# Input products of a state-space scan in two halves, one of them ahead of the scan before

## The diff under test

States 0 to 5 stay as they are. From state 6 on, `b_select` signals after each of its two matmuls, and the product is made in two instructions of 512 columns, each with its own wait and signal. The first half of state n + 1 is issued ahead of the scan of state n, and its second half after that scan.

```diff
+        HALVED = 6
@@ b_select
                 ins = E.matmul(PS[:, b_bank(n) + h, :], w, a, start=True, stop=True)
-            ins.then_inc(b_full, 1)
+                if n >= HALVED:
+                    ins.then_inc(b_full, 1)
+            if n < HALVED:
+                ins.then_inc(b_full, 1)
@@
+        def halves_to(n, h):
+
+            return n + 1 if n < HALVED else HALVED + 2 * (n - HALVED) + h + 1
+
+        def half_product(eng, n, h):
+
+            eng.wait_ge(b_full, halves_to(n, h))
+            half = PS[:, b_bank(n) + h, :]
+            V.tensor_tensor(half, dtu[:, span(h)], half, ALU.mult).then_inc(bu_done, 1)
+
         def scan(eng, n):
 
             eng.wait_ge(da_done, n + 2)
-            eng.wait_ge(bu_done, n + 1)
+            eng.wait_ge(bu_done, halves_to(n, 1))
@@ l2_dve
             for n in range(1, NS):
-                products(eng, n)
+                if n < HALVED:
+                    products(eng, n)
+                else:
+                    half_product(eng, n, 1)
+                if HALVED <= n + 1 < NS:
+                    half_product(eng, n + 1, 0)
                 scan(eng, n)
```

## The computation

```python
dt = softplus(...)                  # per position and channel
A = -exp(A_log)
def step(h, inp):
    dt_t, B_t, C_t, u_t = inp
    dA = exp(dt_t[:, :, None] * A)
    h = dA * h + dt_t[:, :, None] * B_t[:, None, :] * u_t[:, :, None]
    y = einsum('bdn,bn->bd', h, C_t)
    return (h, y)
```

## Baseline

| | |
|---|---|
| measured time, median of 3 | 191.22 us (190.97 to 191.67) |
| time of the profiled execution | 190.8 us |
| span of its slowest core | 188.8 us |
| VectorE busy | 144.7 us (77%) |
| TensorE busy | 166.1 us (88%) |
| 15 scans of 128x1024 | 34.3 us, 2287 ns each |
| 16 products of 128x1024 | 19.3 us, 1208 ns each |

### Its profile

How to read it: one execution, slowest core, us unless ns; L and a number is a source line. 1 busy time by engine, 2 the same in 40 slices (tenths; PEclk the granted TensorE clock), 3 DMA queues, 4 the chain that set the end, 5 groups by cost and what they waited for, 6 DMA issues and landing times. The chain is left out here.

```text
span 188.8 us, 3112 instructions; the slowest of 8 cores (186.2 to 188.8 us)
## 1 busy us (share of the span) xinstructions
PE 166.1 (88%) x1171; PEld 80.2 (42%) x1180; DVE 144.7 (77%) x229; ACT 106.3 (56%) x195; POOL 85.1 (45%) x62
## 2 busy tenths in 40 slices
PE   7679999899999999998999999997567579999891
PEld 2233445122222223787457634554335346446440
DVE  1784899799997999857643299999999999953711
ACT  2000666789466889544057889996655645802230
POOL 1000019999998762000204700899667567500010
PEclk9996999999999999999999999999999999999999
DMA  5993000000000000000030003200000000000002
GB/s 148 285 272 123 3 0 5 0 0 5 0 0 0 3 0 0 3 0 5 0 111 2 5 14 97 56 0 0 0 3 0 0 0 0 0 3 0 0 0 56
DMA packets 2478, 5.67 MB, mean 30 GB/s; under 512 B 416, under 2 KB 672, under 8 KB 2464
## 3 DMA queue, kind: packets, MB, share of 16 engines
q1 hardware_dynamic: 2384, 5.35, 10.1%
q10 hardware_dynamic: 80, 0.13, 0.2%
HBM read 4.43 MB, written 0.26 MB: 25 GB/s over the span
## 5 line engine op out<-in xcount | busy, mean ns | idle before, releaser
L1744 POOL TENSOR_TENSOR hc<-hS,cs 128x1024 f32<-128x1024 f32 x15 | 35.3, 2365 | 20.5 <-ACT cs L1650 10.2
L712 POOL TENSOR_TENSOR uS<-eS,vS 128x1024 f32<-128x1024 f32 x14 | 27.1, 1968 | 26.3 <-DVE uS L1006 26.3
L1735 DVE TENSOR_TENSOR_SCAN hS<-da,PS 128x1024 f32<-128x1024 f32 x15 | 34.3, 2287 | 1.4
L1650 ACT ACTIVATE cs<-PS 128x1024 f32<-128x1024 f32 x15 | 15.4, 1026 | 12.8 <-PE PS L1501 12.6
L1016 DVE TENSOR_TENSOR on<-PS,rden 128x1024 f32<-128x1024 f32 x16 | 19.4, 1213 | 2.1 <-PE PS L938 1.3
L1025 DVE STREAM_TRANSPOSE oT<-on 128x1024 f32<-128x1024 f32 x16 | 19.9, 1246 | 0.6
L1727 DVE TENSOR_TENSOR PS<-dtu,PS 128x1024 f32<-128x1024 f32 x16 | 19.3, 1208 | 0.0
L410 PE MATMUL PS<-sel 128*128 128x512 bf16 x61 | 17.1, 380 | 0.6 <-issue 0.2
L1643 ACT ACTIVATE da<-dt,An 128x1024 f32<-128x1024 f32 x15 | 17.1, 1141 | 0.0
L804 ACT ACTIVATE uS<-uS 64x1024 f32<-64x1024 f32 x16 | 16.4, 1053 | 0.6
L938 PE MATMUL PS<-uS,taps 128*32 128x512 f32 x128 | 15.4, 598 | 1.0 <-POOL uS L712 0.7
(11 more groups left out here) (319 smaller groups left out, 270.2 us busy)
## 6 DMA issues: line engine op xcount, KB each, us to landing
x<-in_x SPq DMA_DIRECT2D x3, 512.0 KB, 6.5
x<-in_x SPq DMA_DIRECT2D x2, 256.0 KB, 7.8
cst<-in_consts SPq DMA_DIRECT2D x1, 512.0 KB, 10.2
rope<-in_rope SPq DMA_DIRECT2D x1, 512.0 KB, 3.6
pb<-in_pack_b SPq DMA_DIRECT2D x1, 414.0 KB, 9.4
taps<-in_band SPq DMA_DIRECT2D x1, 256.0 KB, 9.1
sel<-in_select SPq DMA_DIRECT2D x1, 256.0 KB, 10.2
stack<-xhi SPq DMA_DIRECT2D x4, 64.0 KB, 2.0
```

The source lines that it names most:

```text
L712: G.tensor_tensor(*weighted(k, hh), ALU.mult).then_inc(u_pool, 1)
L1735: V.tensor_tensor_scan(hS[:, n % RING, :], da[:, n % RING, :], banks(b_bank(n)), 0.0, ALU.mult, ALU.add).then_inc(scan_done, 1)
L1744: G.tensor_tensor(hc[:, n % HC_RING, :], hS[:, n % RING, :], cs[:, n % CS_RING, :], ALU.mult).then_inc(hc_done, 1)
```

## A guess before measuring

VectorE was taken to bound the scan stage; nine shorter steps and two nearly cancelling edges gave 0.98 us, TensorE's refill cut this to some 0.6 us, and 0.8 us was taken: 190.4 us, 8 in 10 between 189.8 and 191.3 us.

## Timing with the edit

| | before | after |
|---|---|---|
| median of 11 runs | 191.22 us (190.22 to 192.26) | 190.14 us (188.64 to 190.83) |
| time of the profiled execution | 190.8 us | 190.4 us |
| span of the slowest core | 188.8 us | 188.6 us |
| first dtu to first xr on VectorE | 60.29 us | 59.06 us |

What follows compares the result with a forecast made beforehand.

Steps and rivals of the forecast that it cites:

- The likeliest class: Whole kernel time: within 0.5% of before, chance 0.60; faster by over 0.5% had 0.33, slower by over 0.5% 0.07.
- VectorE as the bound: Scan stage: VectorE alone sets the pace, 3.50 us per state without idle time; TensorE, ScalarE and GpSimd wait for the scan.
- The step of 3.40 us: Scan stage, nine states: two halves at 0.60 us plus 2.20 us for the scan, 0.10 us less per state.
- counter-term: Early half waits for TensorE's bank refill, ready 0.55 us after the scan's end; step about 3.44 us, saving some 0.6 us.
- the 0.09 us: Between a product's end and its own scan: the signal's time, to be hidden by an independent half product.
- The edges: Edge states nearly cancel: state 5 takes on a half product, about 0.44 us more; state 15 loses one, 0.52 us less.
- The opposite side: Every half pays full latency and signal, 0.78 us; nine states lose 2.3 us, time 193.6 us; slower by over 0.5%: 0.07.

## Afterwards

### Why the prediction was right, and where its terms were off

The prediction was 190.4 us, with a range from 189.8 to 191.3 us; 190.14 us was measured, at a ratio of 0.9937 (0.9909 to 0.9964). Direction and mechanism held. For the time as a whole this is not a sharp test: the gain of 0.8 us that was forecast lies within what the ratio's interval allows, 0.7 to 1.7 us. The likeliest class that it named, a time within 0.5%, was probably missed by little: the ratio says 0.63% faster, with an interval from 0.36% to 0.91%. The scan stage, from the first multiplication dt*u to the first one by silu(z) on VectorE, is the sharp test: its gain was 1.23 us, and two terms of the sum were taken too dear.

**The main cause.** VectorE sets the pace of the scan stage, and before the change it lost time at one edge in every state: the scan reads what the instruction directly ahead of it writes. A whole product held VectorE for 1.30 us when its own scan followed, and for 1.12 us when something independent followed. With an independent half ahead of the scan those 0.18 us are hidden; two halves instead of one product cost about 0.06 us. Net, a state takes 3.37 us and not 3.50 us, and the stage of 16 states 59.06 us and not 60.29 us. With everything as in the changed kernel, but with each scan waiting for the early half also, the stage was 60.88 us and the kernel took 0.26% more than before the change (interval 0.02% to 0.51%). So the hidden wait is the gain.

**VectorE as the bound: right.** It was predicted that VectorE alone sets the pace and that the other engines wait for the scan. In the trace after, TensorE and GpSimd still wait for it, 8.6 and 8.5 us in this stage, ScalarE waits 11.5 us for TensorE, and VectorE waits for no other engine.

**The step of 3.40 us (two halves at 0.60 us, scan 2.20 us): right in kind, 0.03 us too long.** The half's price was read from an instruction with both inputs in SBUF, two of which took 1.29 us together. The halves in PSUM took 1.26 to 1.27 us together, and lasted 0.68 us, not 0.69 us, each; from the first one's start to the scan's start it was 1.18 us. Over nine states that is 0.2 us, and it is most of the 0.25 us by which the sum without the counter-term below, 0.98 us, fell short of 1.23 us.

**What was hidden was named too small.** The prediction spoke of the 0.09 us between the product's end and the start of its scan. But an independent instruction starts some 0.09 us before its predecessor has ended, so a dependent one loses both: 1.30 - 1.12 = 0.18 us. The sum didn't suffer, as it was made from distances between starts.

**The counter-term, a step bound at 3.44 us by TensorE's refill: wrong.** The early half was said to be ready for VectorE 0.55 us after the scan's end, with VectorE free at 0.51 us. This rested on 0.1 us from a matmul's end to the product that waits for it, read from a multi-matmul sum whose single ends were only worked out. Where products really waited for the selection they started 0.03 us (with the whole product ahead of the scan) and 0.06 us (with one signal for both halves) behind the matmul's end. With 0.05 us to the matmul's start and 0.38 us for the matmul, the half is ready, by estimate, 0.46 to 0.49 us after the scan's end, a few hundredths before VectorE is free. In eight of the nine steps the halves show no gap: they span 1.26 to 1.27 us, as they do when both stand directly ahead of their own scan, where nothing waits for a refill, and a step is 3.37 us. Only in the last one did the refill come late. TensorE was still busy with earlier matmuls, its selection began 0.10 us behind the scan's end (158.32 to 158.42) and not 0.05 us, the halves spanned 1.30 us, and the step was 3.41 us. Taking 0.98 us down to 0.8 us for this was the mis-sized step; 1.23 us was measured.

**How near that term is.** With one signal for both matmuls the early half was 0.22 us later, the step 3.58 us and the stage 60.92 us, and the kernel slower than before by 0.45% (0.13% to 0.76%). With the whole product ahead of the scan, which needs both banks refilled, VectorE idled 0.70 us in each state and the kernel took 197.91 us. The half that stays behind the scan covers the refill.

**The edges: right.** State 5 was to pay 0.44 us and paid 0.41 us; state 15 was to save 0.52 us and saved 0.54 us. The stages behind only shifted: from the last multiplication by C to the next one of this stage both kernels take 2.51 us.

**The opposite side, two halves at 1.56 us: half right.** It needed every half to show its full latency. With both halves directly ahead of their scan only the last of them does: the two took 1.36 us to the scan, the step was 3.56 us, and the kernel took 0.5% more than before the change (0.24% to 0.77%). So halving alone makes the kernel slower, though by 0.6 us in the stage and not by 2.3 us.

### What to carry to other kernels

Where one engine sets the pace and alternates between a producer and its own consumer, price the dependent edge from distances between starts (here 1.30 us dependent, 1.12 us independent), and put an independent instruction of the next round in between. If that needs a buffer which another engine refills only now, move no more of it ahead than the refill allows, keep the rest behind to cover the refill, and let the refilling engine signal piece by piece. Cutting an instruction in two gains nothing by itself (here it cost 0.06 us per state).

### What the runs showed of the hardware

With the whole product ahead of the scan TensorE's granted clock fell within the stage, though its work was that of the other kernels. That kernel was executed once. In the table by stretch of core 3 (us, busy us and number of matmuls, granted clock, share of the DMA engines, GB/s) it is 0.57 in two stretches, a mixture of the levels 2.4 and 1.2 GHz:

```profile
132.00:140.00 8.00, 5.59 (x30) 0.92 0.01 2
140.00:148.00 8.00, 6.83 (x26) 0.57 0.00 0
148.00:156.00 8.00, 4.47 (x28) 1.00 0.00 0
156.00:164.00 8.00, 6.87 (x28) 0.57 0.00 0
```

In that kernel TensorE sat idle for 1.77 us in a step of 4.12 us, at full clock, ahead of the refill, where in the changed kernel it idled for 1.02 us of 3.37 us. That idle time alone doesn't explain the fall: core 1 had it in the same steps and kept a clock of 1.00 throughout the stage, so why it fell on some cores only stays open. At the lower clock two matmuls of the selection for C took 1.06 us instead of 0.60 us:

```profile
144.51 1.06 PE L1502 MATMUL PS<-stack,sel 96*128 96x512 bf16 x2
...
148.25 0.60 PE L1502 MATMUL PS<-stack,sel 96*128 96x512 bf16 x2
```

and the product behind a refill came 1.13 us and not 0.70 us after VectorE became free. That core had the longest stage, 68.0 us, where the three cores with a mean granted clock of 0.999 or 1.000 had 66.2 us. In the kernels before and after the change, the clock was 1.00 from 132 to 164 us on all eight cores.
